# A delta-rule recurrence on VectorE and GpSimd: VectorE's state moved to PSUM, keys innermost

**Profiler page.** The page is one execution under the profiler, slowest core; times in us unless marked ns, Lnnn a source line. Parts: engine busy times, 40 slices in busy tenths (PEclk is TensorE's granted clock), DMA queues, the critical chain, the costliest instruction groups (busy, mean ns, idle before and its releaser), DMA issues. The chain is left out here.

```text
span 4952.5 us, 115202 instructions
## 1 busy us (share of the span) xinstructions
PE 3870.1 (78%) x39477; PEld 2685.6 (54%) x39477; DVE 4060.2 (82%) x8443; ACT 2603.5 (53%) x4957; POOL 3038.1 (61%) x2931
## 2 busy tenths in 40 slices
PE   1000129998999989999899989999899997649997
PEld 1000016776477755777466764777557773537775
DVE  8997849998899978999799988999789997662334
ACT  1000017776477755777377764777467773313332
POOL 5884638987398846988199963989378980000000
PEclk7555559999999999999999999999999998869998
DMA  0001011111011111111111110111111110000000
GB/s 19 0 0 17 9 49 36 40 36 54 23 36 39 37 45 32 36 41 36 39 38 36 40 54 19 40 36 40 41 33 39 36 40 20 0 5 7 11 8 21
DMA packets 74712, 147.11 MB, mean 30 GB/s; under 512 B 24058, under 2 KB 45748, under 8 KB 72244
## 3 DMA queue, kind: packets, MB, share of 16 engines
q1 hardware_dynamic: 74164, 139.97, 9.6%
HBM read 33.44 MB, written 5.77 MB: 8 GB/s over the span
## 5 line engine op out<-in xcount | busy, mean ns | idle before, releaser
L629 POOL TENSOR_TENSOR b_qk<-b_qk,b_m 128x512 f32<-128x512 f32 x768 | 971.2, 1275 | 316.2 <-DVE b_m L1027 315.3
L702 PE MATMUL b_PQ<-b_wqkv,b_xst 128*128 128x512 f32 x1536 | 827.7, 623 | 130.7 <-DVE b_m L1027 44.9
L636 POOL TENSOR_TENSOR b_qk<-b_qk,b_rn 128x512 f32<-128x512 f32 x768 | 776.8, 1043 | 99.7 <-DVE b_rn L1049 99.7
L1024 DVE TENSOR_TENSOR b_qk<-b_PQ,b_tab 128x512 f32<-128x512 f32 x768 | 524.4, 683 | 87.3 <-ACT b_sq L887 79.8
L887 ACT ACTIVATE b_sq<-b_PQ 128x512 f32<-128x512 f32 x768 | 464.1, 605 | 199.6 <-DVE b_ss L1032 98.8
L921 ACT COPY b_PTz<-b_PT 64x512 f32<-64x512 f32 x768 | 443.9, 578 | 219.1 <-PE b_PT L744 213.7
L1027 DVE TENSOR_TENSOR b_m<-b_PQ,b_tab 128x512 f32<-128x512 f32 x768 | 522.4, 680 | 5.8 <-POOL b_qk L629 5.8
L652 POOL TENSOR_TENSOR b_Sm<-b_Sm,b_rinv 128x512 f32<-128x512 f32 x384 | 401.3, 1045 | 191.9 <-DVE b_rinv L1072 191.9
L1032 DVE TENSOR_REDUCE b_ss<-b_sq 128x8 f32<-128x512 f32 x768 | 502.8, 675 | 0.0
L720 PEld LDWEIGHTS b_PT<-identf,b_qk 128*128 128x128 f32 x3072 | 364.5, 141 | 215.0 <-issue 192.5
L702 PEld LDWEIGHTS b_PQ<-b_wqkv,b_xst 128*128 128x128 f32 x1536 | 246.5, 190 | 411.0 <-DVE b_m L1027 239.8
(11 more groups left out here) (245 smaller groups left out, 8021.3 us busy)
## 6 DMA issues: line engine op xcount, KB each, us to landing
b_VS<-b_V SPq DMA_DIRECT2D x192, 384.0 KB, 3.5
b_VS<-b_V SPq DMA_DIRECT2D x192, 128.0 KB, 3.3
b_wqkv<-in_L_ffn_Wqkv_dram SPq DMA_DIRECT2D x6, 1536.0 KB, 7.6
b_tab<-in_rot_dram SPq DMA_DIRECT2D x6, 1024.0 KB, 8.4
d_w<-in_L_ffn_W_dram SPq DMA_DIRECT2D x32, 128.0 KB, 2.1
b_wo<-in_L_ffn_Wo_dram SPq DMA_DIRECT2D x6, 512.0 KB, 4.0
a_X<-in_L_attn_x_dram SPq DMA_DIRECT2D x1, 2048.0 KB, 7.9
x<-a_X SPq DMA_DIRECT2D x1, 2048.0 KB, 6.3
```

What stands on the lines that cost most here:

```text
L629: pool.tensor_tensor(x, x, m2[:, c % 2, :], ALU.add).then_inc(summed, 1)
L636: pool.tensor_tensor(x, x, rn[:, j % 2, 8 * c:8 * c + 8].unsqueeze(2).broadcast_to([P, 8, DH]), ALU.mult)\
L702: pe.matmul(PQ[c % 2][:, :], xst[:, j % 2, :], wqkv[:, c * 512:(c + 1) * 512], start=True, stop=True)\
L1024: dve.tensor_tensor(qk[:, j % 2, c * 512:(c + 1) * 512].rearrange("p (h d) -> p h d", d=DH), src, ctab, ALU.mult)
```

**Old kernel.**

| | before |
|---|---|
| median of 3 runs | 4955.29 us |
| profiled execution, its own time | 4954.34 us |
| its span in the profile | 4952.5 us |
| busy, whole span: TensorE, VectorE, ScalarE, GpSimd | 3870.1, 4060.2, 2603.5, 3038.1 us |
| busy from 40 to 340 us: VectorE, GpSimd, ScalarE | 277.11, 249.69, 6.51 us |
| first instruction of the recurrence, VectorE | at 61.64 us |
| issue of the DMA that stores Z | at 441.96 us |
| first instruction of the scan over chunks | at 459.08 us |

**Computes.**

```python
rk = x.reshape(B, T, H, 8);  rk = rk / max(norm(rk), 1e-12)
wk = rk shifted by one position
v, gate, beta = x @ Wv.T, sigmoid(x @ Wg.T), sigmoid(x @ Wb.T)
def step(S, inp):                        # S: B x H x 8 x 8
    rk_t, wk_t, v_t, g_t, b_t = inp
    pred = einsum('bhk,bhkd->bhd', wk_t, S)
    err = (v_t - pred) * b_t[..., None]
    S = S + wk_t[..., None] * err[..., None, :]
    o = einsum('bhk,bhkd->bhd', rk_t, S) * g_t[..., None]
    return S, o
out = o @ Wo.T
```

**Modification.** VectorE's Z (now called ZP) and the small rows that it reads and writes (pr) lie in PSUM; GpSimd's Z stays in SBUF. In ZP the 8 keys are the innermost index. The gate beta is multiplied into a copy of the keys, WB, once for all steps, and E needs one subtraction. ScalarE copies the rows of every step into PH, and Z into an array Zc of another order, from which it is stored. The loop is written out. In the scan and in `outputs` the operands have the keys innermost too, and on VectorE S0 and the sums lie in PSUM.

```diff
+        ZP = ctx.enter_context(nc.psum_tensor("a_ZP", [P, 4 * BANK], F32))
+        pr = ZP[:, 3 * BANK:3 * BANK + 3 * KD].rearrange("p (h c) -> p h c", h=ND)
+        WB = xn
-            step(eng.tensor_tensor(tmp[:, a:b], Z[:, a:b], w.unsqueeze(3).broadcast_to([P, n, DK, HZ]), ALU.mult))
-                step(eng.tensor_reduce(out, tmp[:, a:b].rearrange("p h k c -> p h c k"), AX.X, ALU.add))
-            step(eng.tensor_tensor(E[:, a:b], rd, nbi.unsqueeze(2).broadcast_to([P, n, HZ]), ALU.mult))
-            step(eng.tensor_tensor(E[:, a:b, DK:HZ], E[:, a:b, DK:HZ], bv, ALU.add))
-            step(eng.tensor_tensor(tmp[:, a:b], w.unsqueeze(3).broadcast_to([P, n, DK, HZ]),
-                                   E[:, a:b].unsqueeze(2).broadcast_to([P, n, DK, HZ]), ALU.mult))
-            step(eng.tensor_tensor(Z[:, a:b], Z[:, a:b], tmp[:, a:b], ALU.add))
+        def read_dve(dve, step, i):
+            step(dve.tensor_tensor(t, z, keys(R, i, 0, ND).unsqueeze(2).broadcast_to([P, ND, HZ, DK]), ALU.mult))
+            if i > 0:
+                dve.wait_ge(ph_dve, i)
+            step(dve.tensor_reduce(pr[:, :, 0:HZ], t, AX.X, ALU.add))
+        def step_dve(dve, step, i):
+            read_dve(dve, step, i)
+            step(dve.tensor_tensor(pr[:, :, HZ:HZ + DK], pr[:, :, 0:DK], keys(V, i, 0, ND), ALU.subtract))
+            e = pr[:, :, DK:HZ + DK].unsqueeze(3).broadcast_to([P, ND, HZ, DK])
+            step(dve.tensor_tensor(t, e, keys(WB, i, 0, ND).unsqueeze(2).broadcast_to([P, ND, HZ, DK]), ALU.mult))
+            dve.sem_inc(p_read, 1)
+            step(dve.tensor_tensor(z, z, tmp[:, :].rearrange("p (h a n) -> p h a n", h=ND, a=2)[:, :, ::-1, :], ALU.add))
+        def step_pool(pool, step, i):
+            read_pool(pool, step, i)      # product, three halving sums; the last waits for ph_pool
+            step(pool.tensor_tensor(Eq[:, :, :], vq[:, i], prq[:, :, :], ALU.subtract))
+            step(pool.tensor_tensor(tmpq[:, :, :, :], w.unsqueeze(3).broadcast_to([P, NQ, DK, HZ]),
+                                    Eq[:, :, :].unsqueeze(2).broadcast_to([P, NQ, DK, HZ]), ALU.mult))
+            step(pool.tensor_tensor(Zq[:, :, :, :], Zq[:, :, :, :], tmpq[:, :, :, :], ALU.add))
...
+            # outputs on VectorE: s0 and o4 in PSUM
+                step(dve.tensor_tensor(x, s0, ph.unsqueeze(2).broadcast_to([P, ND, DK, DK]), ALU.mult))
+                step(dve.tensor_reduce(o4[:, u % 4, :].rearrange("p (h j) -> p h j", j=DK), x, AX.X, ALU.add))
...
+            # ScalarE
+            for i in range(L + 1):
+                act.wait_ge(p_read, i + 1)
+                for a in range(2):
+                    ins = act.copy(PH[:, i, a, 0:KD].rearrange("p (h j) -> p h j", j=DK), pr[:, :, a * DK:(a + 1) * DK])
+                ins.then_inc(ph_dve, 1)
+                act.wait_ge(q_read, i + 1)
+                for a in range(2):
+                    ins = act.copy(PH[:, i, a, KD:D].rearrange("p (h j) -> p h j", j=DK), prq[:, :, a * DK:(a + 1) * DK])
+                ins.then_inc(ph_pool, 1)
+                if i == L - 1:
+                    act.wait_ge(z_ready, 2)
...
+                    act.copy(Zc[:, ND:H, 1], Zq[:, :, :, 0:DK].rearrange("p h k j -> p h j k")).then_inc(z_copied, 1)
...
+            # VectorE, once the previous chunk's last keys have come in
+            step(dve.tensor_tensor(WB[:, :, 0:KD].rearrange("p l (h k) -> p l h k", k=DK),
+                                   R[:, 0:L, 0:KD].rearrange("p l (h k) -> p l h k", k=DK),
+                                   nbeta[:, :, 0:ND].unsqueeze(3).broadcast_to([P, L, ND, DK]), ALU.mult))
...
             # scan over chunks
-                step(dve.tensor_tensor(stmp[:, :, :, :], ZS[:, c, :, 0:DK].unsqueeze(2).broadcast_to([BH, DK, DK, DK]),
-                                       SI[:, c].rearrange("p m j -> p j m").unsqueeze(1).broadcast_to([BH, DK, DK, DK]), ALU.mult))
+                step(dve.tensor_tensor(stmp[:, :, :, :], ZS[:, c, 0].unsqueeze(1).broadcast_to([BH, DK, DK, DK]),
+                                       SI[:, c].unsqueeze(2).broadcast_to([BH, DK, DK, DK]), ALU.mult))
```

More of the change, by code:

```diff
@@ L91, in stage_a @@
     HALF = 64
-    DVE_HEADS, POOL_HEADS = (0, 11), (11, 16)
-    UN = 4
-    assert H == 16 and L % UN == 0
+    ND = 11
+    NQ = H - ND
+    KD, SD = ND * DK, ND * DK * DK
+    BANK = 512
+    assert H == 16 and 2 * SD <= 3 * BANK and 3 * KD <= BANK
     with ExitStack() as ctx:
@@ L106, in stage_a @@
         nbeta = sb("nbeta", [P, L, H])
[L107 to L111, removed]
+        PH = sb("PH", [P, L + 1, 2, D])
+        tmp = sb("tmp", [P, 2 * SD])
+        Zq = sb("Zq", [P, NQ, DK, HZ])
+        tmpq = sb("tmpq", [P, NQ, DK, HZ])
+        treeq = sb("treeq", [P, NQ, DK // 2, HZ])
+        prq = sb("prq", [P, NQ, HZ])
+        Eq = sb("Eq", [P, NQ, HZ])
+        Zc = sb("Zc", [P, H, 2, DK, DK])
         ss = sb("ss", [P, L * H])
@@ L115, in stage_a @@
         half = sb("half", [P, L * H])
-        ZS = sb("ZS", [B * H, NC, DK, HZ])
+        late = sb("late", [P, NC * 2 * DK * DK])
+        vq = late[:, 0:L * NQ * HZ].rearrange("p (l h c) -> p l h c", l=L, h=NQ)
+        ZS = late[0:B * H, :].rearrange("p (c a j k) -> p c a j k", c=NC, a=2, j=DK)
         SI = sb("SI", [B * H, NC, DK, DK])
@@ L126, in stage_a @@
         PT = [pb("PT0"), pb("PT1")]
-        PV = [pb("PV%d" % k) for k in range(4)]
+        ZP = ctx.enter_context(nc.psum_tensor("a_ZP", [P, 4 * BANK], F32))
+        PV = [pb("PV0"), pb("PV1"), ZP[:, 0:BANK], ZP[:, BANK:2 * BANK]]
+        pr = ZP[:, 3 * BANK:3 * BANK + 3 * KD].rearrange("p (h c) -> p h c", h=ND)
+        WB = xn
         x_in, w_in, prev_in, z_out, zs_in, s_out, s0_in, x1_out = (
@@ L132, in stage_a @@
         dve_own, pool_own, dve_run, pool_run = sem("a_dve_own"), sem("a_pool_own"), sem("a_dve_run"), sem("a_pool_run")
-        pool_apart = sem("a_pool_apart")
+        p_read, q_read, ph_dve, ph_pool = sem("a_p_read"), sem("a_q_read"), sem("a_ph_dve"), sem("a_ph_pool")
+        vq_ready, z_copied = sem("a_vq_ready"), sem("a_z_copied")
         normed, r_ready, w_turned, wT_ready, turned, xT_ready, projected, v_ready, gb_ready = (
@@ L170, in state_step @@
[L170 to L179, removed]
-            step(eng.tensor_tensor(E[:, a:b], rd, nbi.unsqueeze(2).broadcast_to([P, n, HZ]), ALU.mult))
-            apart(eng, on_pool)
-            step(eng.tensor_tensor(E[:, a:b, DK:HZ], E[:, a:b, DK:HZ], bv, ALU.add))
-            apart(eng, on_pool)
-            step(eng.tensor_tensor(tmp[:, a:b], w.unsqueeze(3).broadcast_to([P, n, DK, HZ]),
-                                   E[:, a:b].unsqueeze(2).broadcast_to([P, n, DK, HZ]), ALU.mult))
-            step(eng.tensor_tensor(Z[:, a:b], Z[:, a:b], tmp[:, a:b], ALU.add))
@@ L188, in recurrence @@
[L188 to L206, removed]
-            for u in range(L):
[L208 to L218, removed]
-                if u % 4 == 3:
[L220 to L223, removed]
@@ new lines, in stage_a @@
+        keys = lambda t, i, a, b: t[:, i, a * DK:b * DK].rearrange("p (h k) -> p h k", k=DK)
+        def read_dve(dve, step, i):
+            z = ZP[:, 0:2 * SD].rearrange("p (h c k) -> p h c k", h=ND, k=DK)
+            t = tmp[:, :].rearrange("p (h c k) -> p h c k", h=ND, k=DK)
+            step(dve.tensor_tensor(t, z, keys(R, i, 0, ND).unsqueeze(2).broadcast_to([P, ND, HZ, DK]), ALU.mult))
+            if i > 0:
+                dve.wait_ge(ph_dve, i)
+            step(dve.tensor_reduce(pr[:, :, 0:HZ], t, AX.X, ALU.add))
@@ new lines, in step_dve @@
+        def step_dve(dve, step, i):
+            read_dve(dve, step, i)
+            step(dve.tensor_tensor(pr[:, :, HZ:HZ + DK], pr[:, :, 0:DK], keys(V, i, 0, ND), ALU.subtract))
+            t = tmp[:, :].rearrange("p (h c k) -> p h c k", h=ND, k=DK)
+            e = pr[:, :, DK:HZ + DK].unsqueeze(3).broadcast_to([P, ND, HZ, DK])
+            step(dve.tensor_tensor(t, e, keys(WB, i, 0, ND).unsqueeze(2).broadcast_to([P, ND, HZ, DK]), ALU.mult))
+            dve.sem_inc(p_read, 1)
+            z = ZP[:, 0:2 * SD].rearrange("p (h a n) -> p h a n", h=ND, a=2)
+            step(dve.tensor_tensor(z, z, tmp[:, :].rearrange("p (h a n) -> p h a n", h=ND, a=2)[:, :, ::-1, :], ALU.add))
@@ new lines, in read_pool @@
+        def read_pool(pool, step, i):
+            w = keys(R, i, ND, H)
+            step(pool.tensor_tensor(tmpq[:, :, :, :], Zq[:, :, :, :], w.unsqueeze(3).broadcast_to([P, NQ, DK, HZ]), ALU.mult))
+            step(pool.tensor_tensor(treeq[:, :, :, :], tmpq[:, :, 0:4], tmpq[:, :, 4:8], ALU.add))
+            step(pool.tensor_tensor(treeq[:, :, 0:2], treeq[:, :, 0:2], treeq[:, :, 2:4], ALU.add))
+            if i > 0:
+                pool.wait_ge(ph_pool, i)
+            step(pool.tensor_tensor(prq[:, :, :], treeq[:, :, 0], treeq[:, :, 1], ALU.add))
+            pool.sem_inc(q_read, 1)
@@ new lines, in step_pool @@
+        def step_pool(pool, step, i):
+            read_pool(pool, step, i)
```

(102 more changed lines are left out.)

**Estimate beforehand.** It took the first stage to run alone, slowed by VectorE and GpSimd excluding each other on SBUF operands; recurrence 142, scan 14, outputs 34, less a few us for waits, gave 185 us saved: 4770 us, range 4748 to 4808.

**Effect.** The kernel now needs 4.0% less time.

| | before | after |
|---|---|---|
| median | 4956.55 us (4 runs, 4951.18 to 4958.64) | 4754.84 us (4 runs, 4753.7 to 4757.21) |
| ratio, 95% interval | | 0.9595 [0.9579, 0.9612] |
| span of the profiled execution | 4952.5 us | 4755.2 us |
| VectorE's first instruction of the recurrence | 61.64 us | 60.05 us |
| one step of VectorE, from product to product, mean of 32 | 11.55 us | 7.05 us |

A forecast was written before the change was run, and what follows sets the result against it.

The forecast's parts named there:

- That nothing overlaps the first stage, so that its gain reaches the end: First stage: it runs alone, with nothing of stage b overlapping, so what it saves should reach the end.
- That long instructions were waits for the other engine: Recurrence: VectorE's and GpSimd's operations on two SBUF operands exclude each other; VectorE's sum takes 2.58 us, against 1.62 before they meet.
- That PSUM operands cost VectorE nothing: VectorE's products and sums: one operand in PSUM brings no surcharge and no waiting, 1.62 us each in the recurrence.
- The way to 4975 us: Recurrence: PSUM operands cost VectorE twice the time, step 13 us, recurrence 40 us more, rest gives back 20; slower: chance 0.03.
- A step of 7.2 us, from 7.0 on VectorE and 7.1 on GpSimd: Recurrence: each engine's step with its gaps, tied by ScalarE's copies; 7.2 us a step, 230 us for 32.
- The reduction from 2.5 to 1.6 us by its layout: VectorE's step in the recurrence: with keys innermost the reduction takes about 1.6 us instead of 2.5.
- The start delayed by 5 us, the copy of Z adding 3: Around the recurrence: WB delays its start by 5 us, the copy of Z adds 3; the recurrence gives 142 us.
- The scan, 14 us: Scan after the recurrence: its 30 products fall from 1.065 to about 0.6 us, saving 14 us.
- The outputs, 34 us: Outputs: GpSimd ends last, after 121 us; undisturbed it needs 10.84 us per four positions, 87 for all, saving 34.

**Why the prediction was right.**

The kernel went from 4956.55 to 4754.84 us (ratio 0.9595 [0.9579, 0.9612]); 4770 us had been forecast, with a range of 4748 to 4808. The main cause is the one that was named: VectorE's products and sums with two SBUF operands no longer exclude GpSimd's instructions. With the state and the small rows of the recurrence put back in SBUF, and all the rest of the change kept, the kernel took 4871.56 us, and Z was stored 118.3 us later than in the changed kernel, out of the 153.8 us that the change gains up to there. With VectorE's part of the outputs put back in SBUF, another 20 us were lost.

- **That nothing overlaps the first stage, so that its gain reaches the end**: right. The first instruction of stage b comes 208.4 us earlier, and the medians differ by 201.7 us. The later stages, whose code is the same, took 4236.2 us in the profile before and 4247.3 after. In the profiles of variants of the changed kernel they took 4239.1 to 4245.2 us, in that of the old kernel with GpSimd's recurrence delayed 4235.0. Whether those few us belong to the change was not settled.
- **That long instructions were waits for the other engine**: right. The old kernel with GpSimd's recurrence started after VectorE's showed the same code at 1625 ns instead of 2480 (VectorE's sum) and 857 ns instead of 1928 (GpSimd's sum of 320 elements). The Trainium skill, in "SBUF — State Buffer", section "Who interferes with whom", says that a VectorE instruction with two SBUF inputs contends with a GpSimd instruction that reads SBUF, and one with at most one such input, outside the two-port modes, does not. The runs agree instruction by instruction: with only the small rows in SBUF, the one large product that got two SBUF inputs went from 1624 to 2634 ns, the other two stayed at 1624 and 1633. (The small subtraction beside it, with two SBUF inputs as well, went only from 257 to 304.)
- **That PSUM operands cost VectorE nothing**: right. A product of 1408 elements takes 1624 ns with one operand in PSUM and 1626 with both in SBUF and GpSimd idle; the sum that reads and writes PSUM takes 1633. The way to 4975 us, double time for PSUM, did not come.
- **A step of 7.2 us, from 7.0 on VectorE and 7.1 on GpSimd**: nearly. It is 7.05 us on VectorE, which sets the pace, and 6.81 on GpSimd, whose gaps between instructions are smaller in the written-out loop: about 0.1 us each, against 0.2 in the old loop run alone.
- **The reduction from 2.5 to 1.6 us by its layout**: right, 2509 to 1628 ns. With the keys outermost again in PSUM it took 2532 ns and the kernel 4782.19 us. Its worth hangs on the rest: it is 28.9 us once VectorE sets the pace. With the state in SBUF, the layout, the fewer operations, the written-out loop and the earlier start brought 35.5 us together (Z stored at 406.44 instead of 441.96 us).
- **The start delayed by 5 us, the copy of Z adding 3**: the first was wrong in its sign. The recurrence starts at 60.05 us, not 61.64. Multiplying the keys by the gate beta does take 3.1 us on VectorE, but the products of values and beta that GpSimd made during VectorE's inverse square root are gone, and with them the waits: a product there of 512 elements took 1.45 us beside GpSimd and takes 0.69 now, and the DMA of the last keys is issued at 52.05 us instead of 56.60. It looks like the same exclusion, in a place that the forecast did not look at; no run tested it by itself. The copy of Z costs 2.5 us.
- **The scan, 14 us**: 11.5. Its product fell to 683 ns, not to 600; a fixed part was left out, estimated at 0.15 us from products of 512, 704 and 1408 elements that take 683, 891 and 1624 ns.
- **The outputs, 34 us**: 42.0, the most mis-sized term. They had lasted 124.3 us, where the forecast read 121, which ends with GpSimd's last product and leaves out what follows it; and GpSimd's product, taken at its undisturbed 0.98 us, fell to 0.86, S0 having its keys innermost now. With VectorE's part of the outputs back in SBUF they took 102.3 us: 20 us are the exclusion, and 22 the rest of the change there, by the durations mostly the layout.

The sum came to 185 us for 208.4 measured in the stage, low in the recurrence by 12 and in the outputs by 8, high in the scan by 2.5, with about 5 us taken off for waits that did not come.

**What to carry to other kernels.**

Where VectorE and GpSimd work side by side, add up, per period, the time of VectorE's instructions with two SBUF operands and of GpSimd's instructions: if the period is near that sum, the engines take turns. Here the sum, of the durations that each engine had by itself, was 5.5 + 6.4 = 11.9 us, the period beside each other 11.55 and VectorE's period alone 8.70. A faster layout then helps little: with the state in SBUF, all the rest of the change brought 35.5 us. Moving one operand of each such VectorE instruction to PSUM lets both run at full speed; do it for every one, since the small rows left in SBUF, which touch a single large product, cost 37 of the 153.8 us gained up to the store of Z. Only then did the contiguous reduction show in full, with 0.9 us a step.

**What the runs showed of the hardware that was not expected.**

- The two engines don't exclude each other for the whole of an instruction. A VectorE instruction of 1.62 us finishes 1.47 to 1.49 us after the end of the GpSimd instruction that it waits for (started at 157.12, GpSimd's ended at 157.70, its own at 159.17 us, with the state in SBUF), and GpSimd's next one, of 0.52 us by itself, ends 0.38 us after VectorE's. With the gap between GpSimd's instructions, each of VectorE's large products and sums adds 1.26 us to GpSimd's step and not 1.62. From GpSimd's step without exclusion this gives the period: 6.81 + 1.26 = 8.07 us with one such product, 6.81 + 3 x 1.26 = 10.59 us with three (state and small rows in SBUF), both as measured. For the old kernel, whose GpSimd step took 7.95 us alone, it gives an estimated 11.73 us, and the median of its steps is 11.75. The sum of full durations had given 11.2 us for the case with three.
- VectorE's operations with one tensor operand can wait too: the shift of 512 integers ahead of the recurrence took 1182 ns beside GpSimd's products and takes 428 ns without them, while the reduction of 4096 elements shortly ahead of it took 4.42 us with and without them. The Trainium skill ("SBUF — State Buffer", "Who interferes with whom") lists `tensor_scalar` among what can enter a two-port mode and so contend, and `tensor_reduce` as what never does on trn2; the trace agrees with both.
- An innermost stride of 64 bytes costs a reduction of 1408 elements 2.5 us instead of 1.63, and one of 32 bytes a product of 512 elements 1065 ns instead of 683. GpSimd's product of 320 elements lost less by such a stride, 0.98 against 0.86 us.
